# Low halves of the kept bases split between VectorE and GpSimd, in a GRU layer solved by sweeps

## The chip, the cores and the metric

The kernel runs on the 8 cores of one Trainium2 chip. Core 2b works on batch row b of the four; the odd cores run the same program on zeros, so all eight do the same amount of work. The metric is the device time in microseconds (us) of the slowest core. No core talks to another.

A core has TensorE (matrix products, into the PSUM banks), VectorE (DVE), ScalarE (ACT) and GpSimd (POOL) beside its DMA queues. Each engine takes its instructions in the order in which they were written for it, and waits at semaphores where it needs another engine's result.

## The reference

For each batch row of `x` (512 steps by 512 features) the reference adds a small attention-like layer with a layer norm, and then a GRU run over the 512 steps:

```
r = sigmoid(x W_ir + b_ir + h W_hr + b_hr)
z = sigmoid(x W_iz + b_iz + h W_hz + b_hz)
n = tanh(x W_in + b_in + r * (h W_hn + b_hn))
h_new = (1 - z) * n + z * h
out = x + h_new      (every step; h starts from cond_2048)
```

## The kernel before

A GRU is sequential: each step needs the state before it. The kernel does not run the 512 steps one by one. It guesses all states, computes all gates from the guess with large matrix products, and gets new states from the gates with a scan (`h = z * h_before + (1 - z) * n`, one VectorE instruction for 256 steps). It repeats this 12 times; each pass over all states is a **sweep**, and they converge. The sweeps are one input sweep, 5 coarse ones, one **middle** sweep (MID), 4 **fine** ones (FINE) and a FINAL one.

A sweep has 8 **items**, numbered through from 0 to 95. An item is one **chunk** of 128 features (0 to 3) for one half of the steps (256 steps). `ORDER` gives chunks 0, 1, 0, 1, 2, 3, 2, 3 with halves 0, 0, 1, 1, 0, 0, 1, 1. The middle sweep is items 48 to 55, and the first fine sweep is items 56 to 63. In every sweep an item with an odd number has an odd chunk.

The middle sweep computes the products with higher precision (two matmuls for each, 24 per item) and keeps them as the **base**. The fine and final sweeps compute only what changed since: they multiply the weights with `d`, the difference of the states from those of the middle sweep, and add the kept base. The base of the gates r and n is kept as two half-precision parts, `base_high` and `base_low` (both lie in the memory named wih_sb in the profile), and TensorE brings it back with four identity matmuls at the head of an item (lines 793 and 795) before 12 matmuls on `d` (line 804). An item of a fine sweep needs `d` of four chunks of its half, the last of them just before its last three matmuls. Items 56 and 57 need d of items 48, 49, 52 and 53; items 58 and 59 need those of 50, 51, 54 and 55; item 60 needs 52, 53, 56 and 57, in this order.

The steps of an item, by engine and by the lines of the kernel before:

- VectorE: `preactivations` (in the middle sweep only: r at line 576 into `grz`, named y in the profile, and z at 578), `reset_product` (593 in the middle sweep, 596 in fine ones), `argument` (602), `recurrence` (the scan, 624). In the last coarse sweep also `small_states` (633).
- ScalarE: `reset_gate` (sigmoid at 381, in the middle sweep also the kept product of n at 387; 391 in fine sweeps), `tanh` (422), `update_gate` (403, 404, in the middle sweep also `base_high` at 407), `seed` (416).
- GpSimd: `addend` (306: (1 - z) * n), `low_part` (298: `base_low = grz - base_high`, 512 elements on each partition, middle sweep only), `change` (316: `d`).

`grz` has four slots, so VectorE's and ScalarE's writes for item i wait until `low_part` of item i - 4 has read its slot. There are three banks for the r and n products: TensorE starts item i only after tanh of item i - 3.

The order of the steps on each engine is set by tables: `steps` gives each step a lag (one number each for coarse, middle, fine and input sweeps), sorts by item number plus lag, and the engine's program is written in this order.

Of the kernel before, what the change touches and what calls it, by code (L numbers as in the profile page):

```python
# [47 lines left out]
def cond_resid_gru(nc, x, h0, q, rms_w, wkT, woT, ln_g, ln_b, w_ih, w_hh, b_ih, b_hh, out):  # L48
# [7 lines left out]
    SLOTS = 4  # L56
# [3 lines left out]
    with ExitStack() as ctx:  # L60
# [75 lines left out]
        def halves(t):  # L136
# [24 lines left out]
         top_made, low_made, exp_made, den_inv, exp_turned, exp_ready, values_done, values_out, proj_done, xb_ready, whh_diff_ready, steps_far, far_ready, far_within,  # L161
         y_ready, stats_ready, mv_ready, std_ready, rstd_ready, xg_ready, x1_ready, x1_turned, x1T_ready, starts,
         brz_ready, whh16_ready, whh_low_ready, at_mid_ready, rn_done, z_done, z_ready, seeded, grz_ready, r_ready, gi16_ready,
         base_high_ready, base_low_ready, ident16_made, rhn_ready, base_n_ready, npre_ready, n_ready,
         add_ready, h_ready, d_ready, moved_ready, sq_ready, still_ready, still_sum, still_read, flag_ready,
         out_turned, out_ready, out_stored, warm_ready, r_products, r_grz, r_rz, r_rhn, r_npre, r_n, r_add, r_new,
         r_moved, r_sq, r_still, r_h, r_sum, r_read, r_turned, r_out, r_stored) = [sem(n) for n in (
# [2 lines left out]
            "top_made low_made exp_made den_inv exp_turned exp_ready values_done values_out proj_done xb_ready "  # L170
            "whh_diff_ready steps_far far_ready far_within y_ready stats_ready mv_ready std_ready rstd_ready "
            "xg_ready x1_ready x1_turned x1T_ready starts brz_ready whh16_ready whh_low_ready at_mid_ready "
            "rn_done z_done z_ready seeded grz_ready r_ready gi16_ready base_high_ready base_low_ready "
            "ident16_made rhn_ready base_n_ready npre_ready n_ready add_ready h_ready d_ready moved_ready "
            "sq_ready still_ready still_sum still_read flag_ready out_turned out_ready out_stored warm_ready "
            "r_products r_grz r_rz r_rhn r_npre r_n r_add r_new r_moved r_sq r_still r_h r_sum r_read r_turned "
            "r_out r_stored").split()]

        x_in = [sem(f"x_in{n}") for n in range(N)]


        def kind(i):
# [79 lines left out]
        with nc.Block() as block:  # L262
# [16 lines left out]
            @block.gpsimd  # L279
            def _(pool):  # L280
                pool.memset(ident[:], 0.0).then_inc(id_zero, 1)
                pool.wait_ge(id_zero, 1)
                pool.affine_select(out=ident[:], in_=ident[:], compare_op=ALU.not_equal, fill=1.0, base=0,
                                   pattern=[[-1, P]], channel_multiplier=1).then_inc(id_made, 1)

                def narrowed(i):

                    if kind(i) == INPUT:
                        pool.wait_ge(grz_ready, i + 1)
                        pool.tensor_copy(gi16[chunk(i)][:, :, seg(i)], gi[:, chunk(i), 0:2, seg(i)]  # L290
                                         ).then_inc(gi16_ready, 1)

                def low_part(i):

                    if kind(i) == MID:
                        c, s = chunk(i), seg(i)
                        pool.wait_ge(base_high_ready, i % ITEMS + 1)
                        pool.tensor_tensor(base_low[:, c, :, s], grz[:, i % SLOTS], base_high[:, c, :, s],
                                           ALU.subtract).then_inc(base_low_ready, 1)

                def addend(i):
                    pool.wait_ge(n_ready, i + 1)
                    pool.wait_ge(z_ready, i + 1)
                    if i >= SLOTS:
                        pool.wait_ge(h_ready, i - SLOTS + 1)
                    pool.tensor_tensor(add[:, i % SLOTS, :], zc[:, i % SLOTS, :], nt[:, i % SLOTS, :], ALU.mult  # L306
                                       ).then_inc(add_ready, 1)

                def change(i):

                    s = seg(i)
                    if differs(i):
                        pool.wait_ge(h_ready, i + 1)
                        pool.wait_ge(steps_far, 2)
                        cols = slice(s.start + 1, s.stop + 1)
                        pool.tensor_tensor(d16[(i // ITEMS + 1) % 2][:, chunk(i), cols],  # L316
                                          states_out(i)[:, chunk(i), cols], at_mid[:, chunk(i), cols], ALU.subtract
                                          ).then_inc(d_ready, 1)

                def movement(i):  # L320

                    if kind(i) == FINAL:
                        m, s = i % ITEMS, seg(i)
                        cols = slice(s.start + 1, s.stop + 1)
                        pool.wait_ge(h_ready, i + 1)
                        if m >= 2:
                            pool.wait_ge(sq_ready, m - 1)
                        pool.tensor_tensor(moved[:, m % 2, :], h_fin[:, chunk(i), cols], h_cur[:, chunk(i), cols],
                                           ALU.subtract).then_inc(moved_ready, 1)

                for i, step in steps((2.2, 2.75, 2.5, 2.5), (4.05, 3.5, 3.6, 4.2), (1.65, 2.1, 3.3, 1.6),
                                    (2.25, 3.2, 2, 1.75), (3.6, 3.7, 3.8, 3.7)):
                    (addend, change, narrowed, low_part, movement)[step](i)

            @block.scalar
            def _(act):
# [39 lines left out]
                def reset_gate(i):  # L376

                    if kind(i) in (INPUT, MID):
                        act.wait_ge(grz_ready, i + 1 - (N_COARSE * ITEMS if kind(i) == MID else 0))
                        pre = gi[:, chunk(i), GATE_R, seg(i)] if kind(i) == INPUT else grz[:, i % SLOTS, GATE_R, :]  # L380
                        act.activation(rs[:, i % SLOTS, :], pre, ACT.Sigmoid).then_inc(r_ready, 1)
                        kept, b_n = ((gi[:, chunk(i), GATE_N, seg(i)], bih_sb) if kind(i) == INPUT else
                                     (grz[:, i % SLOTS, 1, :], bhh_sb))
                        if kind(i) == MID and i % ITEMS >= SLOTS:
                            act.wait_ge(base_low_ready, i % ITEMS - SLOTS + 1)
                        act.wait_ge(rn_done, i + 1)
                        act.activation(kept, products_n(i), ACT.Identity,  # L387
                                       bias=b_n[:, GATE_N, chunk(i):chunk(i) + 1]).then_inc(base_n_ready, 1)
                    else:
                        act.wait_ge(rn_done, i + 1)  # L390
                        act.activation(rs[:, i % SLOTS, :], products_r(i), ACT.Sigmoid).then_inc(r_ready, 1)  # L391
# [57 lines left out]
                    act.activation(whh_low_n[h // 2][:, h % 2, :], whh_diff[h % 2][:, GATE_N, :], ACT.Copy,  # L449
                                   scale=WEIGHTS_LOW).then_inc(whh_low_ready, 1)  # L450

                for i, step in steps((1, 1.3, 1.2, 1.3), (1.6, 2.15, 1.75, 1.3), (2.2, 2.65, 1.95, 2.2),
                                    (2.4, 1.85, 5.3, 2.9), (4.2, 4.55, 4.3, 3.85), (0, -0.35, -0.2, 0)):
                    (reset_gate, update_gate, tanh, far, squared, seed)[step](i)
                    if step != 2:
                        continue
                    if 3 <= i < 3 + C:
                        low_weights_scaled(i - 3)
                    if i == 0:
                        for n in range(N // SEGS, N):  # L460
                            x1_out(n)
                    elif i <= C:

                        act.wait_ge(whh_in, 16 * C)
                        act.copy(whh16[:, i - 1, :], whh_sb[:, i - 1, :]).then_inc(whh16_ready, 1)

            @block.vector
            def _(dve):
# [92 lines left out]
                def preactivations(i):  # L561
# [9 lines left out]
                    elif kind(i) == MID:  # L571
                        m = i % ITEMS
                        if m >= SLOTS:
                            dve.wait_ge(base_low_ready, m - SLOTS + 1)
                        dve.wait_ge(rn_done, i + 1)
                        dve.tensor_tensor(grz[:, i % SLOTS, GATE_R, :], products_r(i), gi[:, c, GATE_R, s], ALU.add)
                        dve.wait_ge(z_done, i + 1)
                        dve.tensor_tensor(base_z[:, c, s], update(i), gi[:, c, GATE_Z, s], ALU.add  # L578
                                          ).then_inc(grz_ready, 1)
# [48 lines left out]
                def small_states(i):  # L628

                    if next_is_mid(i):  # L630
# [2 lines left out]
                        dve.tensor_scalar(at_mid_small[:, chunk(i), cols], at_mid[:, chunk(i), cols],  # L633
                                          1.0 / WEIGHTS_LOW, None, ALU.mult).then_inc(at_mid_ready, 1)

                def settled(i):

                    if kind(i) == FINAL:
# [8 lines left out]
                    dve.tensor_tensor(o_sb[:, n, :], x1[:, n, :], out_banks[n][:], ALU.add).then_inc(out_ready, 1)  # L647

                last = TOTAL - 1
                for i, step in steps((0.3, 1, 1.6, 1), (0.75, 1.45, 1.3, 1.3), (2.35, 3.15, 2.95, 2.3),  # L650
                                    (1.25, 1.85, 1.45, 1.8), (2.87, 3.18, 2.73, 4.35), (5, 5.35, 5, 4.4)):
                    if i == last and step in (1, 2):

                        output(step - 1)
                    (preactivations, reset_product, recurrence, argument, small_states, settled)[step](i)
                    if step == 2 and i < 2 + C:
                        if 2 <= i:
                            low_weights_made(i - 2)
                    if i == last and step == 2:
                        for n in range(N // SEGS, N):  # L660
                            output(n)
# [9 lines left out]
            def _(pe):  # L671
# [58 lines left out]
                def products(i):  # L730
# [57 lines left out]
                    else:  # L788
                        if SWEEPS[k - 1] == MID:

                            pe.wait_ge(base_low_ready, m + 1)
                        for g in (GATE_R, GATE_N):
                            pe.matmul(places[g], ident16[:], base_high[:, c, KEPT[g], s], start=(g != GATE_N),  # L793
                                      stop=False, skip_group_check=True)
# [182 lines left out]
```

## Time and profile before

| | us |
|---|---|
| median of 3 runs (250.91 to 251.79) | 251.04 |
| the profiled execution | 250.81 |
| its span on the slowest core (core 7) | 249.1 |
| spans of the eight cores | 247.9 to 249.1 |
| TensorE busy in the span | 239.3 (96%) |
| VectorE busy | 187.6 (75%) |
| ScalarE busy | 171.1 (69%) |
| GpSimd busy | 117.6 (47%) |

The span is the time from the first to the last instruction of a core; the rest of the time of an execution, 1.7 us here, lies around it. Times in rows are counted from the start of the span. In rows of the timeline the columns are: start, duration, engine, line, operation, what it writes <- what it reads, shapes, and in brackets the engine's idle time before it with the instruction that ended this. Durations of instructions that follow each other overlap a little, since the next one starts before the last has drained. A group of matmuls that begins after an idle time shows it in brackets as well.

### The profile page before, as it was taken

The numbers are of one execution on the slowest core, as the hardware profiler recorded it, in microseconds if no ns is written. First come the engines' busy times: TensorE is split into PE (matmuls) and PEld (weight loads), VectorE is DVE, ScalarE is ACT, GpSimd is POOL, SyncE is SP. The second block draws the span as 40 slices with busy tenths as digits, with TensorE's granted clock in tenths as the row PEclk, the third lists the DMA queues.
The fourth block names the chain that finished last, engine by engine and source line by source line (L and its number), as shares of the span: only waits on it lengthen the run. The fifth ranks groups of instructions, "written<-read, shape, count | busy, mean of one in ns | idle before, by whom it ended". The sixth has DMA issues, their size and how long they took to land.

```text
span 249.1 us, 5353 instructions; the slowest of 8 cores (247.9 to 249.1 us)
## 1 busy us (share of the span) xinstructions
PE 239.3 (96%) x1800; PEld 196.5 (79%) x1800; DVE 187.6 (75%) x409; ACT 171.1 (69%) x502; POOL 117.6 (47%) x170
## 2 busy tenths in 40 slices
PE   8999999999999999999999999987999999999992
PEld 7931478888888888888888888875888888888781
DVE  1141597245767899999999989878888888888885
ACT  2003322464886987777778758896988888888982
POOL 1000000222232444444444419998777767777971
PEclk9657999999999999999999999999999999999998
DMA  6999910000000000000000000000000000000013
GB/s 146 294 321 351 341 74 0 3 0 0 1 3 0 0 3 0 5 1 0 3 3 0 1 3 1 3 0 0 4 1 3 0 4 1 0 3 3 0 43 128
DMA packets 3087, 10.87 MB, mean 44 GB/s; under 512 B 738, under 2 KB 738, under 8 KB 2804
## 3 DMA queue, kind: packets, MB, share of 16 engines
q1 hardware_dynamic: 2592, 10.49, 12.9%
q8 instruction: 14, 0.23, 0.4%
q10 hardware_dynamic: 468, 0.05, 0.2%
q14 instruction: 13, 0.11, 0.1%
HBM read 9.49 MB, written 1.05 MB: 42 GB/s over the span
## 4 chain that ended last, share of the span: by engine, by line
PE 61%; DVE 13%; ACT 5%; issue 4%; POOL 3%; ACTq 0%; POOLq 0%; DVEq 0%
PE p_rn L804 24%; PE p_z L804 11%; PE p_rn L774 11%; PE p_z L774 6%; PE p_rn L795 3%; PE p_rn L793 3%; DVE p_rn L593 2%; DVE p_rn L602 2%; DVE h L624 2%; PE p_rn L786 1%; PE p_z L786 1%; ACT y L387 1%; DVE wih_sb L578 1%; POOL d L316 1%; DVE xb L647 1%
## 5 line engine op out<-in xcount | busy, mean ns | idle before, releaser
L306 POOL TENSOR_TENSOR add<-wo_sb,x_sb 128x256 f32<-128x256 f32 x96 | 69.9, 729 | 69.7 <-ACT x_sb L422 50.1
L804 PE MATMUL p_rn<-d,whh 128*128 128x256 f16 x320 | 56.0, 273 | 2.9 <-POOL d L316 2.8
L804 PE MATMUL p_rn<-h,whh 128*128 128x256 f16 x320 | 54.8, 273 | 0.0
L422 ACT ACTIVATE x_sb<-p_rn 128x256 f32<-128x256 f32 x96 | 36.8, 383 | 12.3 <-DVE p_rn L590 4.4
L804 PE MATMUL p_z<-d,whh 128*128 128x256 f16 x160 | 43.6, 272 | 0.0
L804 PE MATMUL p_z<-h,whh 128*128 128x256 f16 x160 | 43.6, 272 | 0.0
L391 ACT ACTIVATE wk_sb<-p_rn 128x256 f32<-128x256 f32 x80 | 30.8, 385 | 14.8 <-PE p_rn L804 14.4
L602 DVE TENSOR_TENSOR p_rn<-p_rn,gi 128x256 f32<-128x256 f32 x88 | 38.0, 431 | 2.8
L804 PEld LDWEIGHTS p_rn<-d,whh 128*128 128x128 f16 x320 | 29.5, 98 | 11.5 <-POOL d L316 8.2
L624 DVE TENSOR_TENSOR_SCAN h<-p_z,h,add 128x256 f16<-128x256 f32 x48 | 35.8, 746 | 0.1
L804 PEld LDWEIGHTS p_rn<-h,whh 128*128 128x128 f16 x320 | 31.0, 98 | 4.2 <-DVE h L624 0.4
L404 ACT ACTIVATE p_z<-p_z 128x256 f32<-128x256 f32 x80 | 31.8, 398 | 0.0
L624 DVE TENSOR_TENSOR_SCAN h_cur<-p_z,h_cur,add 128x256 f32<-128x256 f32 x40 | 29.7, 742 | 2.0 <-POOL add L306 2.0
L290 POOL CAST gi_sb<-gi 128x512 f16<-128x512 f32 x8 | 4.9, 611 | 55.3 <-DVE gi L569 55.3
L403 ACT ACTIVATE wo_sb<-p_z 128x256 f32<-128x256 f32 x80 | 30.8, 385 | 0.0
L774 PE MATMUL p_rn<-x1T,wih_sb 128*128 128x256 f32 x128 | 29.0, 380 | 0.2 <-issue 0.2
L316 POOL TENSOR_TENSOR d<-h_cur,h 128x256 f16<-128x256 f32 x40 | 27.1, 676 | 0.7 <-DVE h_cur L624 0.4
L774 PEld LDWEIGHTS p_rn<-x1T,wih_sb 128*128 128x128 f32 x128 | 24.2, 190 | 3.6 <-issue 0.4
L596 DVE TENSOR_TENSOR p_rn<-p_rn,wk_sb 128x256 f32<-128x256 f32 x40 | 17.2, 431 | 9.8 <-ACT wk_sb L391 9.6
L593 DVE SCALAR_TENSOR_TENSOR p_rn<-p_rn,bhh_sb,wk_sb 128x256 f32<-128x256 f32 x48 | 22.6, 472 | 2.5 <-ACT y L387 2.2
L677 PE MATMUL p_rn<-blank 128*128 128x256 f16 x125 | 19.7, 302 | 1.1 <-DVE blank L469 1.1
L677 PEld LDWEIGHTS p_rn<-blank 128*128 128x128 f16 x125 | 15.4, 126 | 5.4 <-issue 2.3
(140 smaller groups left out, 413.3 us busy)
## 6 DMA issues: line engine op xcount, KB each, us to landing
wih_sb<-w_ih SPq DMA_DIRECT2D x4, 768.0 KB, 16.1
whh_sb<-w_hh SPq DMA_DIRECT2D x4, 768.0 KB, 22.1
x_sb<-x SPq DMA_DIRECT2D x4, 256.0 KB, 4.8
wk_sb<-wkT SPq DMA_DIRECT2D x1, 1024.0 KB, 10.8
wo_sb<-woT SPq DMA_DIRECT2D x1, 1024.0 KB, 13.2
out<-xb SPq DMA_DIRECT2D x4, 256.0 KB, 2.1
norm_rows<-ln_b ACTq DMA_DIRECT2D x1, 2.0 KB
norm_rows<-ln_g ACTq DMA_DIRECT2D x1, 2.0 KB
```

Source lines behind the costliest of these rows:

```text
L306: pool.tensor_tensor(add[:, i % SLOTS, :], zc[:, i % SLOTS, :], nt[:, i % SLOTS, :], ALU.mult).then_inc(add_ready, 1)
L316: pool.tensor_tensor(d16[(i // ITEMS + 1) % 2][:, chunk(i), cols], states_out(i)[:, chunk(i), cols], at_mid[:, chunk(i), cols], ALU.subtra ...
L391: act.activation(rs[:, i % SLOTS, :], products_r(i), ACT.Sigmoid).then_inc(r_ready, 1)
L403: act.activation(zc[:, i % SLOTS, :], pre, ACT.Sigmoid, scale=-1.0)
L404: act.activation(update(i), pre, ACT.Sigmoid).then_inc(z_ready, 1)
L422: act.activation(nt[:, i % SLOTS, :], products_n(i), ACT.Tanh).then_inc(n_ready, 1)
L593: dve.scalar_tensor_tensor(out=products_n(i), in0=products_n(i), scalar=b_n, in1=r, op0=ALU.add, op1=ALU.mult).then_inc(rhn_ready, 1)
L602: dve.tensor_tensor(products_n(i), products_n(i), gi[:, chunk(i), GATE_N, seg(i)], ALU.add).then_inc(npre_ready, 1)
L624: dve.tensor_tensor_scan(states[:, chunk(i), s.start + 1:s.stop + 1], update(i), add[:, i % SLOTS, :], states[:, chunk(i), s.start:s.start ...
L677: pe.matmul(place[:, 0:L], blank[:, 0:P], blank[:], start=True, stop=True)
L774: last = pe.matmul(places[g], wih_sb[:, h, columns(g)], x1T[:, h, s], start=(h == 0 and g != GATE_N), stop=(h == C - 1), skip_group_check= ...
L804: last = pe.matmul(places[g], whh16[:, h, columns(g)], states_of(i, h)[:, h, s], start=False, stop=(n == C - 1), skip_group_check=True)
```

## The change

1. `low_part` of the odd chunks (items 49, 51, 53, 55) is taken off GpSimd and is written on VectorE. It is the same subtraction over 512 elements, float32 minus float16 into float16, with both inputs in SBUF. The semaphore `base_low_ready` becomes a pair, one for each engine, and the waits of TensorE, ScalarE and VectorE on it choose by the chunk's parity.
2. The tables of lags are reset for middle and fine sweeps.

```
                def low_part(i):
-                    if kind(i) == MID:
+                    if kind(i) == MID and chunk(i) % 2 == 0:
                         c, s = chunk(i), seg(i)
                         pool.wait_ge(base_high_ready, i % ITEMS + 1)
                         pool.tensor_tensor(base_low[:, c, :, s], grz[:, i % SLOTS], base_high[:, c, :, s],
-                                           ALU.subtract).then_inc(base_low_ready, 1)
+                                           ALU.subtract).then_inc(base_low_pool, 1)
...
+                def low_part(i):
+
+                    if kind(i) == MID and chunk(i) % 2 == 1:
+                        c, s = chunk(i), seg(i)
+                        dve.wait_ge(base_high_ready, i % ITEMS + 1)
+                        dve.tensor_tensor(base_low[:, c, :, s], grz[:, i % SLOTS], base_high[:, c, :, s],
+                                          ALU.subtract).then_inc(base_low_vector, 1)
...
-                for i, step in steps((2.2, 2.75, 2.5, 2.5), (4.05, 3.5, 3.6, 4.2), (1.65, 2.1, 3.3, 1.6),
+                for i, step in steps((2.2, 2.75, 1.9, 2.5), (4.05, 3.5, 3.6, 4.2), (1.65, 2, 3.3, 1.6),
...
-                            dve.wait_ge(base_low_ready, m - SLOTS + 1)
+                            dve.wait_ge(base_low_ready[c % 2], (m - SLOTS) // 2 + 1)
...
-                            pe.wait_ge(base_low_ready, m + 1)
+                            pe.wait_ge(base_low_ready[c % 2], m // 2 + 1)
```

What the tables change in the order of the instructions is little. ScalarE's program keeps its order word for word, and so do the final sweep and the coarse ones on every engine. Three places differ.

The first is on VectorE, in the middle sweep, between the scan of item 48 (into h_cur) and the reset product of item 50 (p_rn2). Before:

```order
L576 TENSOR_TENSOR y<-p_rn2,gi 128x256
L578 TENSOR_TENSOR wih_sb<-p_z0,gi 128x256
L624 SCALAR_TENSOR_TENSOR h_cur<-p_z3,h_cur,add 128x256
L593 SCALAR_TENSOR_TENSOR p_rn2<-p_rn2,bhh_sb,wk_sb 128x256
L602 TENSOR_TENSOR p_rn2<-p_rn2,gi 128x256
```

In the changed kernel (whose lines are numbered one higher here) it reads:

```order
L577 TENSOR_TENSOR y<-p_rn2,gi 128x256
L579 TENSOR_TENSOR wih_sb<-p_z0,gi 128x256
L625 SCALAR_TENSOR_TENSOR h_cur<-p_z3,h_cur,add 128x256
L642 TENSOR_TENSOR wih_sb<-y,wih_sb 128x2x256
L594 SCALAR_TENSOR_TENSOR p_rn2<-p_rn2,bhh_sb,wk_sb 128x256
L603 TENSOR_TENSOR p_rn2<-p_rn2,gi 128x256
```

The low part of item 49 (L642) now stands between them; those of items 51 and 53 stand at the same place two and four items on, behind the scans of items 50 and 52.

The second is where the middle sweep ends on VectorE: the scan of item 54, reset product and argument of item 56, scan of item 55. Before:

```order
L624 SCALAR_TENSOR_TENSOR h_cur<-p_z4,h_cur,add 128x256
L596 TENSOR_TENSOR p_rn2<-p_rn2,wk_sb 128x256
L602 TENSOR_TENSOR p_rn2<-p_rn2,gi 128x256
L624 SCALAR_TENSOR_TENSOR h_cur<-p_z0,h_cur,add 128x256
L596 TENSOR_TENSOR p_rn0<-p_rn0,wk_sb 128x256
```

In the changed kernel:

```order
L625 SCALAR_TENSOR_TENSOR h_cur<-p_z4,h_cur,add 128x256
L597 TENSOR_TENSOR p_rn2<-p_rn2,wk_sb 128x256
L603 TENSOR_TENSOR p_rn2<-p_rn2,gi 128x256
L642 TENSOR_TENSOR wih_sb<-y,wih_sb 128x2x256
L625 SCALAR_TENSOR_TENSOR h_cur<-p_z0,h_cur,add 128x256
L597 TENSOR_TENSOR p_rn0<-p_rn0,wk_sb 128x256
```

The low part of item 55 stands ahead of the scan of item 55.

The third is GpSimd from the change of item 53 on (addend, low part, change of item 54, and so on). Before:

```order
L316 TENSOR_TENSOR d16_1<-h_cur,h16_0 128x256
L306 TENSOR_TENSOR add<-wo_sb,x_sb 128x256
L298 TENSOR_TENSOR wih_sb<-y,wih_sb 128x2x256
L316 TENSOR_TENSOR d16_1<-h_cur,h16_0 128x256
L306 TENSOR_TENSOR add<-wo_sb,x_sb 128x256
L298 TENSOR_TENSOR wih_sb<-y,wih_sb 128x2x256
L316 TENSOR_TENSOR d16_1<-h_cur,h16_0 128x256
L306 TENSOR_TENSOR add<-wo_sb,x_sb 128x256 x2
L316 TENSOR_TENSOR d16_0<-h_cur,h16_0 128x256
```

In the changed kernel:

```order
L317 TENSOR_TENSOR d16_1<-h_cur,h16_0 128x256
L307 TENSOR_TENSOR add<-wo_sb,x_sb 128x256
L299 TENSOR_TENSOR wih_sb<-y,wih_sb 128x2x256
L317 TENSOR_TENSOR d16_1<-h_cur,h16_0 128x256
L307 TENSOR_TENSOR add<-wo_sb,x_sb 128x256 x2
L317 TENSOR_TENSOR d16_1<-h_cur,h16_0 128x256
L307 TENSOR_TENSOR add<-wo_sb,x_sb 128x256
L317 TENSOR_TENSOR d16_0<-h_cur,h16_0 128x256
```

The low part of item 55 is gone, and the addend of item 56 stands ahead of the change of item 55 instead of behind it.

## Rows read from the trace of the kernel before

**Rows 1.** Busy time by stretch: core, window, its length, then each engine
```profile
144.00:163.00 19.00, 19.00 (x176) 16.85 (x174) 16.62 (x38) 15.18 (x43) 13.85 (x18) 1.00 0.01 2
163.00:177.00 14.00, 11.69 (x105) 9.64 (x103) 10.76 (x23) 11.65 (x38) 12.21 (x17) 1.00 0.00 1
```

**Rows 2.** Timeline of TensorE: last matmuls on d of items 56, 58, 60
```profile
164.91 0.39 PE L804 MATMUL p_rn<-d,whh 128*128 128x256 f16 x2 [0.68 <-POOL d L316]
...
169.78 0.39 PE L804 MATMUL p_rn<-d,whh 128*128 128x256 f16 x2 [1.19 <-POOL d L316]
...
173.90 0.39 PE L804 MATMUL p_rn<-d,whh 128*128 128x256 f16 x2 [0.44 <-POOL d L316]
```

**Rows 3.** Timeline of TensorE and GpSimd in a fine sweep, items 66 to 68
```profile
184.86 0.39 PE L804 MATMUL p_rn<-d,whh 128*128 128x256 f16 x2
...
188.51 0.39 PE L804 MATMUL p_rn<-d,whh 128*128 128x256 f16 x2
```
```profile
187.10 0.72 POOL L306 TENSOR_TENSOR add<-wo_sb,x_sb 128x256 f32<-128x256 f32 x1 [0.53 <-ACT x_sb L422]
187.78 0.67 POOL L316 TENSOR_TENSOR d<-h_cur,h 128x256 f16<-128x256 f32 x1
```

**Rows 4.** Timeline of VectorE: item 50, preactivation 55, scan 53, argument 56
```profile
150.14 0.41 DVE L576 TENSOR_TENSOR y<-p_rn,gi 128x256 f32<-128x256 f32 x1
...
150.80 0.74 DVE L624 TENSOR_TENSOR_SCAN h_cur<-p_z,h_cur,add 128x256 f32<-128x256 f32 x1
151.73 0.49 DVE L593 SCALAR_TENSOR_TENSOR p_rn<-p_rn,bhh_sb,wk_sb 128x256 f32<-128x256 f32 x1 [0.19 <-ACT y L387]
152.25 0.43 DVE L602 TENSOR_TENSOR p_rn<-p_rn,gi 128x256 f32<-128x256 f32 x1
152.60 0.41 DVE L576 TENSOR_TENSOR y<-p_rn,gi 128x256 f32<-128x256 f32 x1
...
162.69 0.42 DVE L576 TENSOR_TENSOR y<-p_rn,gi 128x256 f32<-128x256 f32 x1
...
163.37 0.74 DVE L624 TENSOR_TENSOR_SCAN h_cur<-p_z,h_cur,add 128x256 f32<-128x256 f32 x1
...
166.75 0.43 DVE L602 TENSOR_TENSOR p_rn<-p_rn,gi 128x256 f32<-128x256 f32 x1
```

**Rows 5.** Timeline of ScalarE, item 50 in the middle sweep
```profile
150.91 0.42 ACT L381 ACTIVATE wk_sb<-y 128x256 f32<-128x256 f32 x1 [0.34 <-DVE wih_sb L578]
151.24 0.46 ACT L387 ACTIVATE y<-p_rn,bhh_sb 128x256 f32<-128x256 f32 x1
```

**Rows 6.** Timeline: three VectorE subtractions over 512 elements, GpSimd's cast around their start
```profile
60.44 1.87 DVE L612 TENSOR_TENSOR h_cur<-whh_sb,whh 128x512 f32<-128x512 f32 x3
```
```profile
59.92 0.61 POOL L290 CAST gi_sb<-gi 128x512 f16<-128x512 f32 x1 [2.61 <-DVE gi L569]
```

**Rows 7.** Timeline of GpSimd: change 53 to change 55
```profile
164.19 0.67 POOL L316 TENSOR_TENSOR d<-h_cur,h 128x256 f16<-128x256 f32 x1
164.81 0.73 POOL L306 TENSOR_TENSOR add<-wo_sb,x_sb 128x256 f32<-128x256 f32 x1
165.50 1.15 POOL L298 TENSOR_TENSOR wih_sb<-y,wih_sb 128x512 f16<-128x512 f32 x1
166.62 0.67 POOL L316 TENSOR_TENSOR d<-h_cur,h 128x256 f16<-128x256 f32 x1
167.25 0.72 POOL L306 TENSOR_TENSOR add<-wo_sb,x_sb 128x256 f32<-128x256 f32 x1
...
169.05 0.67 POOL L316 TENSOR_TENSOR d<-h_cur,h 128x256 f16<-128x256 f32 x1
```

**Rows 8.** Timeline of VectorE and GpSimd: two small-state instructions and an addend
```profile
144.49 0.62 DVE L633 TENSOR_SCALAR x1T<-h 128x255 f16<-128x255 f16 x1
...
147.48 0.22 DVE L633 TENSOR_SCALAR x1T<-h 128x255 f16<-128x255 f16 x1
```
```profile
144.30 0.73 POOL L306 TENSOR_TENSOR add<-wo_sb,x_sb 128x256 f32<-128x256 f32 x1 [0.92 <-ACT x_sb L422]
```

More of the change, by code:

```diff
@@ L163, in cond_resid_gru @@
          brz_ready, whh16_ready, whh_low_ready, at_mid_ready, rn_done, z_done, z_ready, seeded, grz_ready, r_ready, gi16_ready,
-         base_high_ready, base_low_ready, ident16_made, rhn_ready, base_n_ready, npre_ready, n_ready,
+         base_high_ready, base_low_pool, base_low_vector, ident16_made, rhn_ready, base_n_ready, npre_ready, n_ready,
          add_ready, h_ready, d_ready, moved_ready, sq_ready, still_ready, still_sum, still_read, flag_ready,
@@ L172, in cond_resid_gru @@
             "xg_ready x1_ready x1_turned x1T_ready starts brz_ready whh16_ready whh_low_ready at_mid_ready "
-            "rn_done z_done z_ready seeded grz_ready r_ready gi16_ready base_high_ready base_low_ready "
+            "rn_done z_done z_ready seeded grz_ready r_ready gi16_ready base_high_ready base_low_pool base_low_vector "
             "ident16_made rhn_ready base_n_ready npre_ready n_ready add_ready h_ready d_ready moved_ready "
@@ L179, in cond_resid_gru @@
         x_in = [sem(f"x_in{n}") for n in range(N)]
+        base_low_ready = (base_low_pool, base_low_vector)
         def kind(i):
@@ L329, in movement @@
                                            ALU.subtract).then_inc(moved_ready, 1)
-                for i, step in steps((2.2, 2.75, 2.5, 2.5), (4.05, 3.5, 3.6, 4.2), (1.65, 2.1, 3.3, 1.6),
-                                    (2.25, 3.2, 2, 1.75), (3.6, 3.7, 3.8, 3.7)):
+                for i, step in steps((2.2, 2.75, 1.9, 2.5), (4.05, 3.5, 3.6, 4.2), (1.65, 2, 3.3, 1.6),
+                                    (2.25, 3.2, 2, 1.75), (3.6, 4.05, 3.8, 3.7)):
                     (addend, change, narrowed, low_part, movement)[step](i)
@@ L384, in reset_gate @@
                         if kind(i) == MID and i % ITEMS >= SLOTS:
-                            act.wait_ge(base_low_ready, i % ITEMS - SLOTS + 1)
+                            act.wait_ge(base_low_ready[chunk(i) % 2], (i % ITEMS - SLOTS) // 2 + 1)
                         act.wait_ge(rn_done, i + 1)
@@ L450, in low_weights_scaled @@
                                    scale=WEIGHTS_LOW).then_inc(whh_low_ready, 1)
-                for i, step in steps((1, 1.3, 1.2, 1.3), (1.6, 2.15, 1.75, 1.3), (2.2, 2.65, 1.95, 2.2),
-                                    (2.4, 1.85, 5.3, 2.9), (4.2, 4.55, 4.3, 3.85), (0, -0.35, -0.2, 0)):
+                for i, step in steps((1, 1.3, 1.2, 1.3), (1.6, 2.15, 1.75, 1.3), (2.2, 2.45, 1.95, 2.2),
+                                    (2.4, 2.45, 5.3, 2.9), (4.2, 4.35, 4.3, 3.85), (0, -0.7, -0.2, 0)):
                     (reset_gate, update_gate, tanh, far, squared, seed)[step](i)
@@ L649, in _ @@
                 last = TOTAL - 1
-                for i, step in steps((0.3, 1, 1.6, 1), (0.75, 1.45, 1.3, 1.3), (2.35, 3.15, 2.95, 2.3),
-                                    (1.25, 1.85, 1.45, 1.8), (2.87, 3.18, 2.73, 4.35), (5, 5.35, 5, 4.4)):
+                for i, step in steps((0.3, 1, 1.6, 1), (0.75, 1.8, 1.3, 1.3), (2.35, 3.15, 2.95, 2.3),
+                                    (1.25, 1.85, 1.45, 1.8), (2.87, 3.18, 3.08, 4.35), (5, 5.35, 5, 4.4),
+                                    (3, 2.6, 3, 3)):
                     if i == last and step in (1, 2):
                         output(step - 1)
-                    (preactivations, reset_product, recurrence, argument, small_states, settled)[step](i)
+                    (preactivations, reset_product, recurrence, argument, small_states, settled, low_part)[step](i)
                     if step == 2 and i < 2 + C:
```

## The prediction

> **What bounds the kernel now.** I read the profile in this order: the table of engines over time, the busy time of the two stretches that the change touches, TensorE's waits there, and then back from each wait along the engine that ended it. TensorE is busy in nearly every slice of the span, so an edit on VectorE or GpSimd counts only where TensorE waits for it. In the middle sweep (144 to 163 us) TensorE shows no idle time at all. In the 14 us behind it, where the first fine items run, it is busy for 11.69 of 14 [rows 1]. The missing 2.31 us are three waits, all of the same kind: 0.68, 1.19 and 0.44 us ahead of the last matmuls on `d` of items 56, 58 and 60, and all three are ended by GpSimd's `change` [rows 2]. I call these three starts t56 = 164.91, t58 = 169.78 and t60 = 173.90. They are 4.87 and 4.12 us apart.
>
> From t60 on the kernel settles into a fixed beat: t66 = 184.86 and t68 = 188.51, so 3.65 us for two items [rows 3]. The beat is a circle of queues, not of matmuls: 32 matmuls 0.11 us apart take 3.5. From t the circle runs over ScalarE's sigmoid, VectorE's two instructions, the tanh, then the addend on GpSimd (187.10) and the change that is written behind it (187.78), which releases the next t at 188.51. No lag of this beat changes, and nothing behind t60 changes place. So **the end of the kernel moves by as much as t60 moves**, and the whole question is where t60 lands.
>
> Behind t56 the bound is GpSimd: from change 53 (164.19) to change 55 (169.05) it works without a gap, with both low parts, 1.15 us each, in the row [rows 7]. Ahead of t56 the bound is another. Change 53 waits for VectorE's scan 53 (163.37), and this stands behind the preactivation of item 55 (162.69) [rows 4]. VectorE and ScalarE there hand one item's work to and fro: 150.14 preactivation, 150.91 sigmoid, 151.24 kept product, 151.73 reset product, 152.25 argument, 152.60 the next preactivation, 2.46 us in all [rows 4, 5]. VectorE's only spare time in this circle is between the scan and the reset product, 0.19 us.
>
> **The change part by part.**
>
> *The low parts on VectorE (49, 51, 53).* The nearest instruction is the subtraction of the same size and with both inputs in SBUF, three of which take 1.87 us; with 0.68 for the last to end, they start 0.60 apart [rows 6]. The scan at 150.80 lasts 0.74, and VectorE starts its next instruction about 0.07 before the end of the last, so at 151.47. With a low part in between, the reset product comes at 151.47 + 0.60 = 152.07 and not at 151.73: **+0.34 us on the circle**. This happens in front of items 50, 52 and 54, thus 3 x 0.34 = 1.02 by the preactivation of item 55. A part of it is free: from 150.14 five circles of 2.46 end at 162.44, but this preactivation starts at 162.69, because TensorE's products for item 55 were only then done. 1.02 - 0.25 = **+0.77 on t56**. Bounds of the price: an instruction of half the size would cost 0.34 and push 0.08 a time, which the 0.25 hide (0); one of GpSimd's length here, 1.15, would push 0.88 a time (+2.4). I take 0.60, since both engine and form are the same as in the row.
>
> *The low part taken off GpSimd (49, 51, 53).* GpSimd's time there is covered: the change of the even items starts when the scan is done in any case. Worth nothing before t56.
>
> *Low part 55 off GpSimd, addend 56 ahead of change 55.* From change 53 to change 54 nothing is removed: 166.62 - 164.19 = 2.43, with low part 54 in it [rows 7]. Then addend 55 (0.63 later, 0.73 long), scan 55 behind it (0.03 and 0.74) and change 55 behind that (0.04). Addend 56 starts while the scan runs and needs 0.69 of its 0.8, so it hides. In all 4.60 from change 53 to change 55, where the rows have 4.86: **-0.26 on t58 - t56**. What is late next is scan 55, no longer GpSimd.
>
> *t58 to t60.* Before, GpSimd came to addends 56 and 57 only after change 55, and the scans behind them were late; this made 4.12 of what elsewhere is 3.65. Now addend 56 is done. With the beat of [rows 3] from t58 on: **-0.47**.
>
> The sum without any contention: 0.77 - 0.26 - 0.47 = +0.04 us.
>
> *Do the two engines disturb each other?* The small-state instruction takes 0.22 us while GpSimd is idle (147.48). At 144.49 it takes 0.62 and ends at 145.11, 0.08 after the addend of GpSimd that started at 144.30 and ends at 145.03 [rows 8]. So here is a VectorE instruction that does nothing until GpSimd's is over. The scans, with one SBUF tensor only, keep their 0.74 beside a busy GpSimd. The subtractions, with two, overlap GpSimd's cast by 0.09 us (60.44 to 60.53) and are not lengthened, which is too little to tell [rows 6]. So no row shows which kind the low part is. Bounds: nothing, or each low part and GpSimd exclude each other. I take exclusion as the likelier, because the low part needs two streams out of SBUF and the undisturbed ones need one.
>
> The Trainium skill says the same in SBUF — State Buffer (section on the engine ports): a VectorE instruction with two SBUF inputs and a GpSimd instruction that reads SBUF take one shared port pair as a lock, the first keeps it for its whole length, and the other stands still. Rows 8 agree for one kind of instruction, and no row here shows the kind with two inputs. By that rule the sum is the one of the next paragraph, without it the +0.04 above.
>
> *Price of exclusion.* Who meets whom follows from the starts. Preactivation 51 comes at 152.60 + 0.34 = 152.94, preactivation 52 at 155.40, scan 50 at 156.06 (0.66 on, as in item 50) and low part 51 at 156.73. GpSimd meanwhile makes change 49 behind scan 49 (153.60 + 0.74 + 0.04 = 154.38), addend 50 at 155.01 and low part 50 from 155.70 to 156.85. The two overlap by 0.12 us, of which VectorE's start-up hides most; with two items' circles and another push they meet alike at low parts 52 (to 162.13) and 53 (from 162.01). Some 0.03 each, **+0.05 on t56**, which becomes 164.91 + 0.77 + 0.05 = 165.73. Change 53 then starts at 165.00 and change 54, 2.43 on, runs from 167.43 to 168.10. Argument 56 stands at 166.75 + 0.85 = 167.6 and low part 55 behind it at 167.95: it waits until 168.10, reads for 0.57 and holds off addend 55, which would start at 168.06. Scan 55 and change 55 move with it: **+0.57**. Sum: 0.04 + 0.05 + 0.57 = **+0.66 us**. In the profiled execution 249.1 becomes 249.8 for the span and 250.81 becomes 251.5; that execution lies 0.23 under the median, so the median goes to 251.04 + 0.66 = 251.7.
>
> The new waits by semaphore (ScalarE and VectorE for a slot of `grz`, TensorE for the low parts) cost nothing: each low part is over at least one item before its slot is written again, and TensorE needs low part 49 at item 57 and low part 55 only at item 63.
>
> **The rivals.**
>
> *No exclusion*, +0.04: 251.1. For it: the subtractions show no lengthening. Against it: they had hardly anything to collide with.
>
> *GpSimd wins each contest*, and this is the slower side. Low part 51 ends its wait 0.04 after change 50 could start. If change 50 gets in first, VectorE stands another 0.63 (a change's start to the next start, 166.62 to 167.25). The same at low part 53 makes t56 = 165.73 + 2 x 0.63, less some slack, about 166.96. Low part 55 behind addend 55 instead of ahead of it gives t58 at +5.07 and t60 at +3.65: 175.68, **+1.78 us, 252.8**. It decides once GpSimd's next instruction is ready before the lock comes free, which is 0.04 us away at low parts 51 and 53.
>
> *The push on VectorE hides.* If low parts overlap better than in [rows 6], or the scans shift into other gaps, t56 stays at 164.91 and only the gains remain: -0.26 - 0.47 = -0.73, **250.3**. Against it: VectorE's spare time of 0.19 in a circle against 0.60.
>
> *The change does not do what it says.* ScalarE's order does not move at all and the rest moves at three places only; if the circle of the middle sweep were TensorE's and not VectorE's, time would stay at 251.0. The rows of item 50 speak against it.
>
> **How the numbers follow.** Forecast (exclusion, +0.3 to +1.2): 0.45. No exclusion (-0.2 to +0.3), with no effect in it: 0.27. GpSimd wins (over +1.2): 0.15. Push hidden (-0.2 to -1.2): 0.10, and a larger gain 0.03. For 8 in 10 the range needs the first two, most of the hidden push and most of the third: 250.3 to 252.8. What a measurement of this kernel can tell from no change is about 0.5%, 1.26 us: faster than 249.8 has 0.05, slower than 252.3 has 0.15, and 0.80 lie between.
>
> **What would show it.** In the changed kernel's profile: low parts on VectorE of 0.68 us alone and longer where GpSimd works beside them; the reset product of item 50 some 0.34 us later after its scan; t56 near 165.7; t58 - t56 near 5.2 with exclusion and 4.6 without; t60 - t58 of 3.65; the beat behind t60 unchanged. The prediction fails if the beat changes, if TensorE waits in the middle sweep, or if t60 moves and the end does not.

## The result, and the profile after

| | before | changed |
|---|---|---|
| median of 22 runs, us | 251.17 | 251.72 |
| ratio | | 1.0019 (1.0011 to 1.0026) |
| profiled execution, us | 250.81 | 251.85 |
| its span on the slowest core | 249.1 | 250.1 |

The changed kernel is 0.2% slower, by 0.28 to 0.65 us, which is below the 0.5% that counts as a change here. The cores' spans within one execution differ by more than that (248.4 to 250.1 in this profile), and the difference arises ahead of what the change touches: the preactivation of item 50 starts between 148.81 and 150.63 on the eight cores. So I measure everything inside one trace, from this start on (called T0: 150.14 before, 150.63 now). From T0 to the start of the last VectorE instruction it takes 97.48 to 97.65 us on the eight cores before, and 98.05 to 98.15 now.

The busy times of the stretches of [rows 1], in the same columns, now read:

```profile
144.00:163.00 19.00, 19.00 (x174) 16.62 (x174) 17.29 (x39) 14.27 (x40) 11.38 (x14) 1.00 0.01 2
163.00:177.00 14.00, 11.19 (x100) 9.23 (x98) 11.86 (x25) 11.80 (x37) 11.09 (x15) 1.00 0.00 1
```

GpSimd has lost 2.5 us of work in the first stretch (11.38 for 13.85), and VectorE has gained 0.7 (17.29 for 16.62). TensorE still has no idle time in the middle sweep, but it is busy for only 11.19 us of the 14 behind it instead of 11.69. The stretches are cut at the same times although everything lies 0.49 us later here, so the positions tell it better. TensorE's matmuls on the last `d` of items 56, 58, 60 and 62, which answer to [rows 2]:

```profile
166.18 0.39 PE L814 MATMUL p_rn<-d,whh 128*128 128x256 f16 x2 [1.38 <-POOL d L317]
...
171.28 0.39 PE L814 MATMUL p_rn<-d,whh 128*128 128x256 f16 x2 [1.43 <-POOL d L317]
...
174.93 0.39 PE L814 MATMUL p_rn<-d,whh 128*128 128x256 f16 x2
...
178.59 0.39 PE L814 MATMUL p_rn<-d,whh 128*128 128x256 f16 x2
```

The wait at t56 has doubled, from 0.68 to 1.38 us, that at t58 has grown from 1.19 to 1.43, and that at t60 has fallen from 0.44 to so little that the row no longer names it. From here on t comes every 3.65 to 3.66 us, as before. VectorE's rows answer to [rows 4]; first items 50 and 51 with low part 49 (L642) between scan and reset product, then low part 51, and at the end low part 55 with scan 55 behind it:

```profile
150.63 0.41 DVE L577 TENSOR_TENSOR y<-p_rn,gi 128x256 f32<-128x256 f32 x1
...
151.29 0.74 DVE L625 TENSOR_TENSOR_SCAN h_cur<-p_z,h_cur,add 128x256 f32<-128x256 f32 x1
151.95 0.67 DVE L642 TENSOR_TENSOR wih_sb<-y,wih_sb 128x512 f16<-128x512 f32 x1
152.53 0.49 DVE L594 SCALAR_TENSOR_TENSOR p_rn<-p_rn,bhh_sb,wk_sb 128x256 f32<-128x256 f32 x1
...
153.39 0.41 DVE L577 TENSOR_TENSOR y<-p_rn,gi 128x256 f32<-128x256 f32 x1
...
157.17 0.73 DVE L642 TENSOR_TENSOR wih_sb<-y,wih_sb 128x512 f16<-128x512 f32 x1
...
168.35 0.76 DVE L642 TENSOR_TENSOR wih_sb<-y,wih_sb 128x512 f16<-128x512 f32 x1
169.72 0.75 DVE L625 TENSOR_TENSOR_SCAN h_cur<-p_z,h_cur,add 128x256 f32<-128x256 f32 x1 [0.62 <-POOL add L307]
```

The circle from one preactivation to the next is 153.39 - 150.63 = 2.76 us where it was 2.46. VectorE's gap of 0.19 us ahead of the reset product is gone, and the low part starts its successor 0.58 us on. GpSimd's rows (changes 48 and 50 and then, where [rows 7] had a low part, addends 55 and 56, and change 55):

```profile
152.11 1.04 POOL L317 TENSOR_TENSOR d<-h_cur,h 128x256 f16<-128x256 f32 x1 [0.25 <-DVE h_cur L625]
...
157.34 1.10 POOL L317 TENSOR_TENSOR d<-h_cur,h 128x256 f16<-128x256 f32 x1
...
168.51 1.86 POOL L307 TENSOR_TENSOR add<-wo_sb,x_sb 128x256 f32<-128x256 f32 x2
170.55 0.67 POOL L317 TENSOR_TENSOR d<-h_cur,h 128x256 f16<-128x256 f32 x1 [0.18 <-DVE h_cur L625]
```

A change takes 0.67 us. The two that start while a low part is on VectorE take 1.04 and 1.10, and addends 55 and 56 together take 1.86 where two of them took 1.41 before. I read these rows as a GpSimd instruction that is recorded as begun and then stands still until VectorE's is over; e4 and e5 below test this.

### The profile page after: what moved, and what is told of

It is laid out like the page before. It is cut to its first block, busy times and chain, and to the rows that moved or that the text cites. A ratio compares the mean times of both kernels' runs of the same rounds, so it can differ in the third digit from the quotient of the medians.

```text
span 250.1 us, 5353 instructions; the slowest of 8 cores (248.4 to 250.1 us)
## 1 busy us (share of the span) xinstructions
PE 239.8 (96%) x1800; PEld 196.4 (79%) x1800; DVE 189.7 (76%) x413; ACT 171.1 (68%) x502; POOL 114.6 (46%) x166
## 4 chain that ended last, share of the span: by engine, by line
PE 63%; DVE 13%; ACT 5%; issue 3%; POOL 1%; ACTq 0%; POOLq 0%; DVEq 0%
PE p_rn L814 24%; PE p_z L814 12%; PE p_rn L784 11%; PE p_z L784 6%; PE p_rn L803 3%; PE p_rn L805 3%; DVE p_rn L594 2%; DVE h L625 2%; PE p_z L796 1%; PE p_rn L796 1%; DVE p_rn L603 1%; DVE y L577 1%; DVE wih_sb L579 1%; DVE xb L656 1%; ACT y L388 1%
## 5 line engine op out<-in xcount | busy, mean ns | idle before, releaser
L317 POOL TENSOR_TENSOR d<-h_cur,h 128x256 f16<-128x256 f32 x40 | 28.2, 705 | 3.5 <-DVE h_cur L625 3.5
```

## The experiments

All positions in us from T0. "End" is the start of the last VectorE instruction of the kernel (the flag), also from T0. The last column compares the times with the kernel before in the same job.

| kernel | t56 | t58 | t60 | t62 | end | ratio to before |
|---|---|---|---|---|---|---|
| before | 14.77 | 19.64 | 23.76 | 27.41 | 97.55 | |
| changed | 15.55 | 20.65 | 24.30 | 27.96 | 98.07 | 1.0019 (1.0011 to 1.0026) |
| e1, low part 55 alone | 14.78 | 19.89 | 23.55 | 27.20 | 97.42 | 0.9991 (0.9980 to 1.0003) |
| e2, low parts 49, 51, 53 alone | 15.56 | 20.43 | 24.55 | 28.21 | 98.38 | 1.0029 (1.0017 to 1.0041) |
| e3, addend 56 behind | 15.54 | 20.65 | 24.76 | 28.41 | 98.50 | 1.0051 (1.0037 to 1.0065) |
| e4, control, two SBUF inputs | 15.53 | 20.63 | 24.28 | 27.93 | 98.01 | 1.0021 (1.0006 to 1.0035) |
| e5, one SBUF input | 15.40 | 20.06 | 23.72 | 27.38 | 97.55 | 1.0000 (0.9988 to 1.0012) |
| e7, low parts 54 and 55 late | 14.78 | 19.22 | 22.97 | 26.71 | 96.81 | 0.9967 (0.9956 to 0.9977) |
| e8, beat's order turned | 15.54 | 20.64 | 24.15 | 27.66 | 98.18 | 1.0027 (1.0015 to 1.0039) |
| e9, e7 and e8 together | 14.78 | 19.23 | 22.74 | 26.58 | 97.29 | 0.9985 (0.9975 to 0.9995) |

My theory was the prediction's: three terms (a push on VectorE ahead of t56, a saving between t56 and t58, the addend's place between t58 and t60), and the mutual exclusion of the two engines on top.

**e1: only low part 55 on VectorE.** In the kernel changed, with `LOW_VECTOR` the items of the middle sweep whose low part VectorE makes:

```
-                    if kind(i) == MID and chunk(i) % 2 == 0:      (GpSimd)
+                    if kind(i) == MID and i % ITEMS not in LOW_VECTOR:
...
-                    if kind(i) == MID and chunk(i) % 2 == 1:      (VectorE)
+                    if kind(i) == MID and i % ITEMS in LOW_VECTOR:
+        LOW_VECTOR = (7,)
```

> Only the low part of item 55 is on VectorE, the other seven are on GpSimd as before; the addend of item 56 stays ahead of the change of item 55. Positions are given from the start of preactivation 50 (before: t56 +14.77, t58 +19.64, t60 +23.76; changed kernel: +15.55, +20.65, +24.30). My theory (the push of the three earlier low parts on VectorE is the whole loss, low part 55 costs 0.3 by exclusion and the addend gives 0.47 back): t56 +14.77, t58 +19.87, t60 +23.5, so 0.25 us faster than before and 0.8 faster than the changed kernel. Rival (the loss comes from the end of the middle sweep, where low part 55 holds off addend 55): t60 as in the changed kernel, +24.3.

```profile
164.78 0.39 PE L817 MATMUL p_rn<-d,whh 128*128 128x256 f16 x2 [0.69 <-POOL d L323]
...
169.89 0.39 PE L817 MATMUL p_rn<-d,whh 128*128 128x256 f16 x2 [1.43 <-POOL d L323]
...
173.55 0.39 PE L817 MATMUL p_rn<-d,whh 128*128 128x256 f16 x2
```

(T0 is 150.00 in this trace.) The three rows are TensorE's waits at t56, t58 and t60. The first is back at its old size of 0.69, the second is that of the changed kernel, the third is gone: all three positions lie within 0.05 of what was written. The gain over the changed kernel is 0.75 us at t60; against the kernel before it is 0.21 us at t60, and the times say 0.9991, with 1 inside the interval.

**e2: the other three alone**, `LOW_VECTOR = (1, 3, 5)` and the addend's fine lag back at 2.5.

> The other part alone: low parts 49, 51 and 53 on VectorE, 55 on GpSimd, and the order of the fine addends as before (addend 56 behind change 55). My theory: t56 +15.55, t58 4.87 later (+20.42), t60 4.12 later (+24.54), 0.78 us slower than before. Rival (taking work from GpSimd ahead of item 56 pays, because its queue is the bound there): t56 at +14.8 or earlier and no loss.

t56 at 15.56 and then the kernel before's own distances, 4.87 and 4.12. Moving GpSimd's work away ahead of t56 gained nothing, and the push on VectorE costs 0.79 us by itself. The rival falls.

**e3: addend 56 behind change 55**, all four low parts on VectorE, fine lag of the addend 2.5.

> The changed kernel, but with addend 56 behind change 55 as before (fine lag of the addend 2.5 in place of 1.9). My theory: t56 +15.55 and t58 +20.65 stay, t60 comes 4.1 and not 3.65 behind t58, +24.75: the addend's place is worth 0.45 us. Rival (t60 follows t58 by the beat in any order): +24.30, no difference.

t60 comes 4.11 behind t58 and not 3.65, so the addend's place alone is worth 0.46 us. The rest of the kernel follows: the end is 0.43 later than in the changed kernel.

**e4 and e5: what makes the engines exclude each other.** e4 replaces the subtraction with a product with zero that reads the same two SBUF tensors; e5 reads the second one from PSUM. Both leave out the low half of these four bases:

```
-                        dve.tensor_tensor(base_low[:, c, :, s], grz[:, i % SLOTS], base_high[:, c, :, s],
-                                          ALU.subtract).then_inc(base_low_vector, 1)
+                        dve.scalar_tensor_tensor(out=base_low[:, c, :, s], in0=base_high[:, c, :, s], scalar=0.0,
+                                                 in1=SECOND, op0=ALU.mult, op1=ALU.mult).then_inc(base_low_vector, 1)
...
e4: SECOND = grz[:, i % SLOTS]
e5: SECOND = update(i).unsqueeze(1).broadcast_to([P, 2, L])
```

> A control for the next run. The four low parts on VectorE are written as a product with zero: base_high x 0 x grz, so base_low is zero for these items and the kept bases lose their low half; both tensors read lie in SBUF as in the changed kernel. The form with a scalar is a little longer (0.75 us for 512 elements in the rows of before, against 0.68). My theory: as the changed kernel, each push 0.06 more, t60 near +24.5; the changes of items 48, 50 and 52 on GpSimd are stretched to 1.0 us or more. Rival (GpSimd is stretched only by the plain subtraction, by the write or by chance): changes of 0.67.

> As the run before, but the second factor is read from the item's PSUM bank (the update gate's values there) and no longer from grz in SBUF. The size, the output, the place and the zeros in base_low are the same; only one SBUF tensor is read. If VectorE and GpSimd exclude each other because of a second SBUF input: changes 48, 50 and 52 last 0.67, the low parts keep one length, addend 55 is not held off, t58 - t56 is 4.6 and not 5.1 to 5.2, and t60 lies 0.6 earlier than in the control. Rival (the writes collide, or the engines always disturb each other): no difference to the control.

Change 48 and addends 55 and 56 on GpSimd in e4:

```profile
151.64 1.04 POOL L323 TENSOR_TENSOR d<-h_cur,h 128x256 f16<-128x256 f32 x1 [0.24 <-DVE h_cur L630]
...
168.02 1.85 POOL L313 TENSOR_TENSOR add<-wo_sb,x_sb 128x256 f32<-128x256 f32 x2
```

and in e5:

```profile
152.09 0.68 POOL L323 TENSOR_TENSOR d<-h_cur,h 128x256 f16<-128x256 f32 x1 [0.24 <-DVE h_cur L630]
...
168.35 1.42 POOL L313 TENSOR_TENSOR add<-wo_sb,x_sb 128x256 f32<-128x256 f32 x2
```

Low parts 49 and 51 on VectorE in e4, and low part 51 in e5:

```profile
151.48 0.67 DVE L647 SCALAR_TENSOR_TENSOR wih_sb<-wih_sb,y 128x512 f16<-128x512 f16 x1
...
156.70 0.73 DVE L647 SCALAR_TENSOR_TENSOR wih_sb<-wih_sb,y 128x512 f16<-128x512 f16 x1
```

```profile
157.15 0.66 DVE L647 SCALAR_TENSOR_TENSOR wih_sb<-wih_sb,p_z 128x512 f16<-128x512 f16 x1
```

With one SBUF input nothing is stretched on either side: GpSimd's change takes 0.68, two addends 1.42, and the low part 0.66. The output, its place and its size are the same in both, so the second SBUF input is the cause and not the write. The Trainium skill says in SBUF — State Buffer (section "Who interferes with whom") that a VectorE instruction with two SBUF inputs contends with a GpSimd instruction that reads SBUF. These traces agree, with 1.04 us against 0.68 us for change 48. The second input costs 24.28 - 23.72 = 0.56 us at t60: 0.13 at t56 and 0.44 between t56 and t58 (5.10 against 4.66). The medians, 251.27 and 251.00, point the same way; their intervals overlap. One expectation missed: the product form was to last 0.75 us and takes 0.67 where nothing stands beside it, the same as the subtraction, so the control came out as the changed kernel within 0.03 from t56 to t62 and within 0.06 at the end.

**e7: low parts 54 and 55 late.** All low parts are on GpSimd, and addend 56 stays ahead of change 55 as in the changed kernel. `own` gives single steps a place of their own in the order:

```
+        LOW_VECTOR = ()
...
-                for i, step in steps((2.2, 2.75, 1.9, 2.5), ...):
+                for i, step in steps((2.2, 2.75, 1.9, 2.5), ..., own={(3, 54): 58.55, (3, 55): 60.7}):
```

> All eight low parts on GpSimd; those of items 54 and 55, which TensorE needs only at items 62 and 63, stand behind change 55 and behind change 57; addend 56 ahead of change 55. My theory (behind t56 GpSimd's queue was the bound, and what is next is the circle over ScalarE): t56 +14.77, t58 +19.1, t60 +22.9, t62 +26.7 where before has +27.41: 0.7 us faster than before. Rival (the low parts cost the same wherever they stand, since the beat has no room for 1.15 us): t62 at +27.4 or later, no gain.

```profile
165.42 0.72 POOL L316 TENSOR_TENSOR add<-wo_sb,x_sb 128x256 f32<-128x256 f32 x1
167.01 0.68 POOL L326 TENSOR_TENSOR d<-h_cur,h 128x256 f16<-128x256 f32 x1 [0.86 <-DVE h_cur L634]
167.64 1.44 POOL L316 TENSOR_TENSOR add<-wo_sb,x_sb 128x256 f32<-128x256 f32 x2
169.23 0.67 POOL L326 TENSOR_TENSOR d<-h_cur,h 128x256 f16<-128x256 f32 x1 [0.15 <-DVE h_cur L634]
169.86 1.16 POOL L308 TENSOR_TENSOR wih_sb<-y,wih_sb 128x512 f16<-128x512 f32 x1
```

(T0 is 150.74.) GpSimd now waits for the scans ahead of changes 54 and 55 (0.86 and 0.15) and makes low part 54 behind change 55, where it costs less: t60 and t62 come 3.75 and 3.74 behind the t ahead of them and not 3.65. t58 comes 0.42, t60 0.79 and t62 0.70 earlier than before, and the end 0.74; t58 is 0.12 later than was written. It is the fastest kernel of the study, 0.9967 of the kernel before: the gain lies in the order of one queue and needs no second engine. It is not the low parts' place alone, since the addend's place, worth 0.46 by e3, has changed as well. How much each of the two gives here was not run.

**e8 and e9: the beat.** The prediction read the 3.65 us beat as a circle in which the addend of item 60 stands ahead of the change of item 59. e8 is the changed kernel with this order turned in the fine sweeps, and e9 adds the same to e7:

```
+    own={(1, j): j + (3.3 if j % 2 == 0 else 2.4) for j in range(TOTAL) if kind(j) == FINE}
```

> The changed kernel with one more edit: in the fine sweeps GpSimd makes change 59 ahead of addend 60 and the pair order becomes addend, addend, change, change (58, 59, then 58, 59). This tests my reading of the beat as a circle of queues with the addend of the next item ahead of the change of the last. My theory: the change then starts 2.43 us behind t and not 2.9, the circle would take 3.2, TensorE's 32 matmuls take 3.50, and the beat falls from 3.655 to 3.50: some 14 pairs by 0.155, about 2 us faster than the changed kernel, 249.7. Rival (the beat is VectorE's or ScalarE's work, or the delayed addends come late for the scans): 3.65 or more, no gain.

> The version that should beat both kernels: all low parts on GpSimd with those of items 54 and 55 late (the gain of 0.7 us measured before), and the new order of the fine sweeps. My theory: the two gains add up but for some 0.2 us, since low part 55 now stands in a fuller queue: about 2.6 us faster than before. Rival (no room for the two late low parts in the tighter beat): no faster than the better of the two alone.

Both expectations missed. e8 was to be some 2 us faster than the changed kernel and took 1.0027 of the time before; e9 was to be 2.6 us faster than before and took 0.9985. The beat did fall, but for three pairs only. TensorE's rows of e8 at t58, t60, t62 and t64 (T0 is 150.18), and the GpSimd changes ahead of the last three:

```profile
170.82 0.39 PE L821 MATMUL p_rn<-d,whh 128*128 128x256 f16 x2 [1.42 <-POOL d L326]
...
174.33 0.38 PE L821 MATMUL p_rn<-d,whh 128*128 128x256 f16 x2
...
177.84 0.38 PE L821 MATMUL p_rn<-d,whh 128*128 128x256 f16 x2
...
181.35 0.39 PE L821 MATMUL p_rn<-d,whh 128*128 128x256 f16 x2
```

```profile
173.29 0.68 POOL L326 TENSOR_TENSOR d<-h_cur,h 128x256 f16<-128x256 f32 x1 [0.63 <-DVE h_cur L634]
...
176.96 0.67 POOL L326 TENSOR_TENSOR d<-h_cur,h 128x256 f16<-128x256 f32 x1 [0.77 <-DVE h_cur L634]
...
180.62 0.68 POOL L326 TENSOR_TENSOR d<-h_cur,h 128x256 f16<-128x256 f32 x1 [0.77 <-DVE h_cur L634]
```

TensorE's steps are 3.51 us, its own pace, so the old circle had been the bound. The changes, however, come every 3.66 from the start: they end 0.36, 0.21 and 0.05 us ahead of t60, t62 and t64. From t64 on the steps are 3.66 again. Two items of e8 further on, first TensorE, then VectorE, then GpSimd:

```profile
192.33 0.39 PE L821 MATMUL p_rn<-d,whh 128*128 128x256 f16 x2
...
196.00 0.39 PE L821 MATMUL p_rn<-d,whh 128*128 128x256 f16 x2
```

```profile
193.00 0.75 DVE L634 TENSOR_TENSOR_SCAN h_cur<-p_z,h_cur,add 128x256 f32<-128x256 f32 x1 [0.49 <-POOL add L316]
193.66 0.41 DVE L606 TENSOR_TENSOR p_rn<-p_rn,wk_sb 128x256 f32<-128x256 f32 x1
194.11 0.43 DVE L612 TENSOR_TENSOR p_rn<-p_rn,gi 128x256 f32<-128x256 f32 x1
194.45 0.74 DVE L634 TENSOR_TENSOR_SCAN h_cur<-p_z,h_cur,add 128x256 f32<-128x256 f32 x1
```

```profile
191.61 0.67 POOL L326 TENSOR_TENSOR d<-h_cur,h 128x256 f16<-128x256 f32 x1 [0.77 <-DVE h_cur L634]
192.23 1.49 POOL L316 TENSOR_TENSOR add<-wo_sb,x_sb 128x256 f32<-128x256 f32 x2
193.83 0.68 POOL L326 TENSOR_TENSOR d<-h_cur,h 128x256 f16<-128x256 f32 x1
195.27 0.67 POOL L326 TENSOR_TENSOR d<-h_cur,h 128x256 f16<-128x256 f32 x1 [0.77 <-DVE h_cur L634]
```

The old circle is open, and a second one has closed: change (191.61), the addend behind it (192.23), the scan that waits for this addend (193.00), reset product and argument (193.66, 194.11), the next scan (194.45), the next change (195.27). It takes 195.27 - 191.61 = 3.66 us and does not go over TensorE at all. My working had placed each step once and had not followed the delayed addend around to the next change.

A beat as long as the old one does not yet explain why e8 and e9 end late. At t90 e8 is still 0.35 ahead of the changed kernel (78.78 against 79.13 from T0). At t92, in the final sweep (items 88 to 95), whose order was not turned, it is 0.12 behind:

```profile
233.18 0.39 PE L821 MATMUL p_rn<-d,whh 128*128 128x256 f16 x2 [0.55 <-POOL d L326]
```

This step takes 4.22 us, where the changed kernel takes 3.75. e9 beside e7 shows the same: level at t90 (77.87 and 77.89), 0.46 behind at t92, and 97.29 against 96.81 at the end. GpSimd, whose change ends this wait of 0.55 us, works in e8 with no gap that a row names from 228.22 to 233.13, so its queue is the likely bound there. No run tried another order for this passage, nor a third order of the queues that might hold the 3.51 us.

## Why the prediction was right

The forecast was 251.7 and +0.66 us; measured were 251.72 and a ratio worth 0.48 us (0.28 to 0.65), 0.54 at t60 and 0.52 at the end in the traces. So the sign, the place and the mechanism held, and the size was a little too large: +0.66 lies just above the interval. That the median fell on 251.7 is in part luck, since the kernel before came out at 251.17 here and not at the 251.04 to which the 0.66 was added. By its steps:

- *The end moves by as much as t60 moves*: held within 0.1 us in the changed kernel and in e1 to e5 (end against t60, both from before: +0.52 and +0.54; -0.13 and -0.21; +0.83 and +0.79; +0.95 and +1.00; +0.46 and +0.52; 0.00 and -0.04). For e7 t62 has to be taken, since a late low part still stands between.
- *The push of the low parts, +0.77 on t56, +0.05 by exclusion*: measured +0.78 together, forecast +0.82. That the two together come so near is luck: e5, without exclusion, has t56 at +0.63, and e4, with it, 0.13 later. The push was put too high, because a low part costs 0.58 and not 0.60 from start to start, and the first circle grew by 0.30, not 0.34. The exclusion was put too low: in the changed kernel the circle with low part 51 takes 2.83 (155.85 to 158.68), in e5 2.76. e1 and e2 show that these three low parts are the whole of it.
- *-0.26 and +0.57 between t56 and t58*: forecast 5.17 us, measured 5.10. Without exclusion e5 gave 4.66 where the prediction had 4.60. Exclusion cost 0.44 here, so the +0.57 was the term that was mis-sized. The prediction's own figures do not quite give it either: 168.10 + 0.57 against 168.06 is 0.61. GpSimd's addend 55 is recorded from 168.51 on and takes 0.45 more than undisturbed. That its start-up runs during the hold would explain the difference; this was not tried.
- *-0.47 between t58 and t60*: 3.65 measured, and e3 gives the addend's place 0.46.
- *Exclusion rather than none*: right, and argued from a row of another kind of instruction only; e4 and e5 are what shows it.
- *Who wins the contest*: at low parts 51, 53 and 55 VectorE, which had waited first, got in each time, although GpSimd's next instruction started 0.17 us behind it at low part 51 (157.34 against 157.17). The slower rival did not happen.
- *The rival of no exclusion* (251.1) and *the hidden push* (250.3) did not happen. e5 is the changed kernel without exclusion, and its t60 lies at -0.04 where this rival had +0.04.
- What was read too simply is the beat itself. The forecast did not rest on more than its staying as it is, which it did; the claim that it is one circle of queues was half of the matter: e8 opened this circle, and a second one of 3.66 us stood behind it.

## What to carry to other kernels

Before work is moved to an engine because its busy share in a stretch is lower, look at what that engine hands over in this stretch and how long its gaps are there: 0.58 us into a gap of 0.19 is a push. Three pushes and the exclusion cost more here than the freed queue and the addend's new place gave back. A step whose result is needed much later should first be moved within its own queue, behind the steps that somebody waits for; a new order of GpSimd's queue gave 0.3% where the split over two engines lost 0.2%. And when one circle of queues is opened, follow the delayed step around until it comes back, since the next circle may be as long.

## What the runs showed of the hardware

An elementwise VectorE instruction with two inputs in SBUF and a GpSimd instruction that reads SBUF do not run side by side: GpSimd's 0.67 us became 1.04 to 1.10 behind a low part, and VectorE's 0.67 became 0.73 to 0.76 where it began in the last 0.2 us of a GpSimd instruction. With the second input in PSUM neither was lengthened. What I had not expected is how little the form mattered: a product with a scalar over 512 elements of float16 and float32 took the same 0.67 us as the plain subtraction, against 0.75 us for such an instruction on float32, with its scalar read from SBUF, elsewhere in the kernel (line 549). The rows point to the scalar and not to the number type: the reset product of the middle sweep, with its scalar read from SBUF, takes 0.49 us, and that of the fine sweeps, a plain product of the same size and type, 0.41 to 0.43. This was not tried by itself.
